# Softmax by quarters inside the recurrent loop, ten expert units a search round, late loads one per round

### What is the reference?

```python
def cell(h, x):
    gi = x @ W_ih + b_ih
    gh = h @ W_hh + b_hh
    ...
    r = jax.nn.sigmoid(i_r + h_r)
    z = jax.nn.sigmoid(i_z + h_z)
    n = jnp.tanh(i_n + r * h_n)
    h_new = (1.0 - z) * n + z * h
...
logits = xf @ router_w + router_b
S = jax.nn.softmax(logits, axis=-1)
G, idx = jax.lax.top_k(S.T, k)          # k = 4096 / 16 = 256
out = jnp.einsum('ekh,hd->ekd', xf[idx], expert_w) + expert_b
y = zeros.at[idx.reshape(-1)].add((G[..., None] * out).reshape(-1, h))
return x + y
```

### Which lines change?

The softmax of a quarter of the tokens (64 steps) is done within the next quarter of the loop: seven small VectorE operations after seven of its steps, and the Exp on ScalarE after an eighth. Only the last quarter is left after the loop. Scores, keys and their transposed copy get buffers of their own, for which two x tiles fewer fit (XS 16). The first half of the last router product no longer waits for the whole last state. The search rounds have 10 expert units instead of 9 and the softmax 20 instead of 28. The expert weights are loaded in four parts after steps 4 to 7, and the late x tiles one after each search round's sum. The last `half_h` is dropped.

```diff
-    XS = 18
+    XS = 16
+    SOFT_AT, EXP_AT = [4, 5, 6, 12, 13, 14, 15], 7
...
-    LAST_UNITS, SOFTMAX_UNITS, ROUND_UNITS, SHORT_UNITS = [3, 6, 6, 6], 28, 9, 4
+    LAST_UNITS, SOFTMAX_UNITS, ROUND_UNITS, SHORT_UNITS = [3, 6, 6, 6], 20, 10, 4
...
-            sp.dma_start(we[:, :, :], expert_w.rearrange("(k p) d -> p k d", p=P)).then_inc(ffn_w_loaded, 16)
...
+                if n == 2:
+                    for k in range(K):
+                        sp.wait_ge(h_ready[1], 4 + k)
+                        sp.dma_start(we[:, k, :], expert_w[k * P:(k + 1) * P, :]).then_inc(ffn_w_loaded, 16)
...
             for n in range(XS, NT):
+                if n > XS:
+                    sp.wait_ge(cnt_all, n - XS)
                 load_xs(n)
...
+            def exp_scores(g):
+                act.wait_ge(shifted, g + 1)
+                nc.scalar.activation(scores, scores, ACT.Exp).then_inc(soft_exp, 1)
...
+                if t % (2 * QUAD * TT) == EXP_AT and t >= 2 * QUAD * TT:
+                    exp_scores(t // (2 * QUAD * TT) - 1)
...
                 g, hi = quad // 2, quad % 2
+                if hi == 0 and g:
+                    pe.wait_ge(log_taken, g)
                 for kc in range(K):
+                    if quad == NT // QUAD - 1 and kc % KH == 0:
+                        pe.wait_ge(h_ready[kc // KH], T)
...
             expert(2)
-            pe.wait_ge(h_ready[1], T)
             router(NT // QUAD - 1)
...
+            def soften(g, i):
+                cols = slice(g * P, (g + 1) * P)
+                def by_row(of):
+                    return of[:, :].unsqueeze(2).broadcast_to([P, P // NE, NE])
+                if chain:
+                    dve.wait_ge(soft, chain)
+                if i == 0:
+                    dve.wait_ge(log_done, 2 * g + 2)
+                    V.transpose(by_token_scores[:, :], log_ps[:, g, :]).then_inc(log_taken, 1)
+                if i == 1:
+                    dve.wait_ge(log_taken, g + 1)
+                    mark(V.tensor_reduce(row[:, :], scores, AX.X, ALU.max))
+                if i == 2:
+                    V.tensor_tensor(scores, scores, by_row(row), ALU.subtract).then_inc(shifted, 1)
+                if i == 3:
+                    dve.wait_ge(soft_exp, g + 1)
+                    mark(V.tensor_reduce(row[:, :], scores, AX.X, ALU.add))
+                if i == 4:
+                    mark(V.reciprocal(row_inv[:, :], row[:, :]))
+                if i == 5:
+                    mark(V.tensor_tensor(scores, scores, by_row(row_inv), ALU.mult))
+                if i == 6:
+                    link(V.transpose(Sc[:, cols], by_token_scores[:, :]))
+                    V.tensor_copy(upper[:, cols], S_halves[:, cols, 1]).then_inc(key_ready, 1)
...
+                quarter, at = divmod(t, 2 * QUAD * TT)
+                if quarter and at in SOFT_AT:
+                    soften(quarter - 1, SOFT_AT.index(at))
+            for i in range(len(SOFT_AT)):
+                soften(NG - 1, i)
+            dve.wait_ge(key_ready, NG)
...
-            link(V.transpose(logits_T, log_ps[:, :, :]))
-            link(V.tensor_reduce(row[:, :], scores, AX.X, ALU.max))
...
```

More of the change, by code:

```diff
@@ L69, in gru_expert_choice_kernel @@
     OUT_ORDER = [next(psum_tiles if i in PSUM_PLACES else stored_tiles) for i in range(NT)]
-    FFN_LOADS = (4 + NI) * 16
+    FFN_LOADS = (3 + NI + K) * 16
     X_DMAS = J * S * 16
@@ L144, in gru_expert_choice_kernel @@
         free = [wih[:, c // G, c % G, :] for c in range(G * K)]
-        Sc, chosen, above, tie, prefix, rank, zeros_w = (free[c] for c in range(7))
-        upper, lower = (free[7].bitcast(U16)[:, c * D:(c + 1) * D] for c in range(2))
+        chosen, above, tie, prefix, rank = (free[c] for c in range(5))
+        lower = free[7].bitcast(U16)[:, 0:D]
         junk = [free[9].bitcast(U16)[:, 0:D], free[10].bitcast(U16)[:, 0:D], free[11].bitcast(U16)[:, 0:D]]
-        logits_T = free[8]
-        scores = logits_T.rearrange("p (n e) -> p n e", e=NE)
+        scores_by_expert = sb("scores_by_expert", [P, D])
+        Sc = scores_by_expert[:, :]
+        upper_bits = sb("upper_bits", [P, D], U16)
+        upper = upper_bits[:, :]
+        by_token_scores = sb("by_token_scores", [P, P])
+        scores = by_token_scores[:, :].rearrange("p (n e) -> p n e", e=NE)
         same_expert = sb("same_expert", [P, P], F16)
@@ L153, in gru_expert_choice_kernel @@
         group_of = sb("group_of", [P, NI])
-        row = sb("row", [P, D // NE])
-        row_inv = sb("row_inv", [P, D // NE])
+        row = sb("row", [P, P // NE])
+        row_inv = sb("row_inv", [P, P // NE])
         thr_upper = sb("thr_upper", [P, 1])
@@ L242, in gru_expert_choice_kernel @@
         soft = sem("soft")
+        log_taken = sem("log_taken")
         soft_exp = sem("soft_exp")
@@ L457, in _ @@
             preset_ffn(IN_LOOP + 5)
-            act.wait_ge(shifted, 1)
-            nc.scalar.activation(scores, scores, ACT.Exp).then_inc(soft_exp, 1)
+            exp_scores(NG - 1)
             def count_third(r, key):
@@ L467, in _ @@
                 if r == 1 or r == UPPER_ROUNDS + 1:
-                    act.wait_ge(key_ready, 1 if r == 1 else 2)
+                    act.wait_ge(key_ready, NG if r == 1 else NG + 1)
                 count_third(r, upper if r <= UPPER_ROUNDS else lower)
@@ L836, in step, with mark, link @@
                 dve.wait_ge(h_ready[1], t + 1)
-                V.tensor_scalar(half_h[:, :, :], by_chunk, 0.5, None, ALU.mult).then_inc(half_h_ready, 1)
+                if t + 1 < T:
+                    V.tensor_scalar(half_h[:, :, :], by_chunk, 0.5, None, ALU.mult).then_inc(half_h_ready, 1)
+            chain = 0
+            def mark(ins):
+                nonlocal chain
+                chain += 1
+                ins.then_inc(soft, 1)
+                return chain
+            def link(ins):
+                mark(ins)
+                dve.wait_ge(soft, chain)
@@ new lines, in _, with start_search @@
+            S_halves = Sc.bitcast(U16).rearrange("p (n two) -> p n two", two=2)
+            def start_search(thr_part, rounds):
+                V.memset(thr_part[:, :], 0.0)
+                for c in range(3):
+                    unit = float(1 << 2 * rounds - 2)
+                    V.memset(steps[:, 0, c:c + 1], (unit, 2 * unit, -3 * unit)[c])
+                    V.memset(steps[:, 0, 3 + c:4 + c], (unit, unit, -unit)[c])
+                    last = V.memset(cand[:, c:c + 1], (unit, 2 * unit, 0.5 - 3 * unit)[c])
+                last.then_inc(cand_ready, 1)
@@ L839, in _ @@
+            V.memset(target[:, 0:2], float(CAP))
+            V.memset(target[:, 2:3], float(2 * CAP - B * T))
+            start_search(thr_upper, UPPER_ROUNDS)
             for t in range(T):
@@ L841, in _ @@
                 step(t)
-                if t == TT:
+                if t == 2 * TT:
                     dve.wait_ge(ffn_w_loaded, FFN_LOADS)
@@ L941, in refine @@
                 prepare(thr_part, new, turned)
-            dve.wait_ge(key_ready, 1)
             count(upper)
@@ L963, in _ @@
             V.tensor_scalar(target[:, 2:3], cnt_ps[:, 0:1], -2.0, float(2 * CAP - B * T), ALU.mult, ALU.add)
-            dve.wait_ge(key_ready, 2)
+            dve.wait_ge(key_ready, NG + 1)
             count(lower)
@@ L978, in _ @@
             S_by_token = Sc.rearrange("p (g b t) -> p b g t", g=NG, b=B)
[L979 to L984, removed]
             V.tensor_scalar(above, Sc, thr[:, :], None, ALU.is_gt, ALU.add, accum_out=cnt[:, 0:1]).then_inc(cnt_own, 1)
@@ L989, in _ @@
             V.tensor_reduce(R[:, :], tie.rearrange("p (s t) -> p s t", s=SEG), AX.X, ALU.add).then_inc(R_ready, 1)
-            prefix_set = mark(V.tensor_tensor_scan(prefix, tie, zeros_w, 0.0, ALU.add, ALU.add))
+            prefix_set = mark(V.tensor_tensor_scan(prefix, tie, zeros16[:, :], 0.0, ALU.add, ALU.add))
             dve.wait_ge(cnt_all, ALL_ROUNDS + 2)
```

### Where does the old version spend its time?

How to read it: one execution, slowest core, us unless ns; L and a number is a source line. 1 busy time by engine, 2 the same in 40 slices (tenths; PEclk the granted TensorE clock), 3 DMA queues, 4 the chain that set the end, 5 groups by cost and what they waited for, 6 DMA issues and landing times.

```text
span 1118.0 us, 61876 instructions
## 1 busy us (share of the span) xinstructions
PE 1099.6 (98%) x27307; PEld 904.6 (81%) x27307; DVE 836.9 (75%) x4504; ACT 407.2 (36%) x1618; POOL 7.0 (1%) x31
## 2 busy tenths in 40 slices
PE   8999999999999999999999999999999999999898
PEld 5778888888888888888888888888888888888772
DVE  5777777777777777777777777777777777776786
ACT  2333333343333333333433433333433334333340
POOL 2000000000000000000000000000000000000000
PEclk9999999999999999999999999999999999999999
DMA  6311111001111111001100000000000000001318
GB/s 250 88 22 22 23 22 23 12 15 21 22 23 22 23 22 23 7 19 22 23 13 14 13 13 13 8 9 13 13 13 13 13 13 4 4 3 52 87 31 274
DMA packets 80258, 36.85 MB, mean 33 GB/s; under 512 B 69987, under 2 KB 69987, under 8 KB 79990
## 3 DMA queue, kind: packets, MB, share of 16 engines
q1 hardware_dynamic: 77648, 28.66, 10.7%
q10 hardware_dynamic: 2342, 4.24, 1.1%
HBM read 24.49 MB, written 8.39 MB: 29 GB/s over the span
## 4 chain that ended last, share of the span: by engine, by line
PE 94%; DVE 3%; DMA 1%; issue 1%; SPq 0%; ACT 0%; DVEq 0%
PE gates L567 59%; PE gates L504 25%; PE ffn_ps L610 5%; PE gates L610 4%; DMA whh<-in_L_cond_W_hh 1%; PE log_ps L619 1%; DVE wih L908 0%; DVE u L794 0%; PE log_ps L691 0%; SPq L275 0%; ACT th L396 0%; DVE zT L801 0%; DVE tok L819 0%; SPq L278 0%; DVE z_h L806 0%
## 5 line engine op out<-in xcount | busy, mean ns | idle before, releaser
L567 PE MATMUL gates<-whh,tok 128*16 128x192 f32 x16384 | 714.0, 326 | 4.9 <-DVE tok L819 2.5
L567 PEld LDWEIGHTS gates<-whh,tok 128*16 128x16 f32 x16384 | 558.9, 124 | 111.2 <-DVE tok L819 4.6
L396 ACT ACTIVATE th<-gates 128x128 f32<-128x128 f32 x512 | 140.2, 274 | 340.9 <-PE gates L567 340.9
L794 DVE SCALAR_TENSOR_TENSOR u<-th,gates 128x64 f32<-128x64 f32 x512 | 113.4, 221 | 198.8 <-ACT th L396 198.8
L401 ACT ACTIVATE n_t<-v 128x64 f32<-128x64 f32 x512 | 131.6, 257 | 277.5 <-DVE v L798 277.5
L504 PE MATMUL gates<-wih,xS 128*32 128x192 f32 x3024 | 146.0, 326 | 0.0
L810 DVE STREAM_TRANSPOSE nT<-n_t 128x64 f32<-128x64 f32 x512 | 123.7, 242 | 0.0
L801 DVE STREAM_TRANSPOSE zT<-th 128x64 f32<-128x64 f32 x512 | 121.5, 237 | 0.0
L798 DVE SCALAR_TENSOR_TENSOR v<-u,gates 128x64 f32<-128x64 f32 x512 | 112.9, 221 | 8.8
L504 PEld LDWEIGHTS gates<-wih,xS 128*32 128x32 f32 x3024 | 98.3, 110 | 22.8
L819 DVE SCALAR_TENSOR_TENSOR tok<-new_n,z_h 128x32 f32<-128x32 f32 x512 | 109.8, 214 | 8.7
(11 more groups left out here) (134 smaller groups left out, 526.8 us busy)
## 6 DMA issues: line engine op xcount, KB each, us to landing
x_in<-in_x SPq DMA_DIRECT2D x248, 32.0 KB, 2.1
xs<-in_x SPq DMA_DIRECT2D x18, 256.0 KB, 3.6
out<-tok SPq DMA_DIRECT2D x16, 256.0 KB, 3.8
out<-tok ACTq DMA_DIRECT2D x16, 256.0 KB, 3.8
wih<-in_L_cond_W_ih SPq DMA_DIRECT2D x4, 768.0 KB, 7.2
whh<-in_L_cond_W_hh SPq DMA_DIRECT2D x4, 768.0 KB, 13.7
whh<-in_x SPq DMA_DIRECT2D x12, 256.0 KB, 5.9
we<-in_L_ffn_expert_w SPq DMA_DIRECT2D x1, 1024.0 KB, 5.2
```

The costliest lines, as they stand in the source:

```text
L396: nc.scalar.activation(th[a][:, :, :].rearrange("p g c -> p (g c)"), gates[t // S % PAIRS][a][:, R_:HN], ACT.Tanh, scale=0.5).then_inc(th_ ...
L567: mm = nc.tensor.matmul(gates[t // S % PAIRS][a][Q * j:Q * j + rows, R_:GC].rearrange("b (g k c) -> b g k c", g=G, k=KH), columns, by_tile ...
L794: V.scalar_tensor_tensor(u[a][:, :], th[a][:, 0, :], 1.0, ps[a][:, HN:GC], ALU.add, ALU.mult).then_inc(u_ready[a], 1)
```

### What were the times without the change?

| | before |
|---|---|
| device time, median of 3 (lowest, highest) | 1116.22 us (1114.98, 1118.48) |
| profiled execution: time, span | 1120.15 us, 1118.0 us |
| TensorE matmul busy | 1099.6 us (98%) |
| VectorE busy | 836.9 us (75%) |
| ScalarE busy | 407.2 us (36%) |
| mean granted TensorE clock | 0.995 |
| chain of waits | TensorE 94%, VectorE 3%, DMA 1%, issue 1% |
| TensorE idle before recurrent products (L567), whole run | 4.9 us |
| data read, written | 24.49 MB, 8.39 MB |

### Did it help?

Run time went down by 0.56%.

| | before | after |
|---|---|---|
| device time, median of 6 runs each (lowest, highest) | 1117.79 us (1114.98, 1119.45) | 1111.3 us (1108.32, 1113.95) |
| profiled execution: time, span | 1120.15, 1118.0 us | 1113.21, 1111.1 us |
| TensorE, VectorE, ScalarE busy | 1099.6, 836.9, 407.2 us | 1096.1, 838.6, 407.3 us |
| mean granted TensorE clock | 0.995 | 0.996 |

The ratio after to before is 0.9944, 95% interval [0.9927, 0.9961]: 6.3 us less, by 4.4 to 8.2 us.

The account below looks back on a forecast made before the run. The prediction took TensorE, busy 98% of the span, to bound the kernel. Its terms summed as 5.1 + 0.5 + 0.3 - 0.5 = 5.4 us, taking 1116.2 to 1110.8 us, range 1107.5 to 1114.5.

Parts of the forecast that it names:

- The holes of 0.6 and 3.1 us and 1.4 us of slow clock: In the search, behind fourteen late x loads queued at once: TensorE standstills and slow matmuls all go, 5.1 us.
- The 13 records that the prediction counted as slow: Expert matmuls before the 56 slow ones in the search, counted with them as about 1.4 us of slow clock.
- its 56: Expert matmuls after the search's holes: 2.89 us, 52 ns each, where 72 take 2.17 us, 30 ns each, later.
- The shorter softmax itself brings nothing on TensorE, as it was filled with units: Softmax after the loop: shortening it gains TensorE nothing, since expert units filled it; 28 become 20.
- Ten units cover VectorE's round, 0.5 us: Search rounds: ten units, about 2.4 us, cover VectorE's round, which nine just fail to do; about 0.5 us gained.
- TensorE's work is fixed: Expert layer: units moved between softmax, search rounds and tail cost nothing by themselves.
- The router product that starts before the last half state: At the loop's end: the last router product starts before the last half state, gaining 0.3 us.
- 0.5 us off for the loop: In the loop: 21 added VectorE operations of about 0.25 us mostly disappear in idle time; 0.5 us deducted.
- The three Exp cost no table load: ScalarE in the loop: Exp ran with no table load ahead of it, so three more cost no reload.
- The strongest way to slower: Spread loads delay instructions by the same total, 24 loop operations each hold up the recurrence 0.25 us: 1122 us; slower 0.07.
- The tail moves as a whole: Tail: DMA engines are full, but weights and last tiles both come about 5 us earlier, so all of it shifts.

### Why was the prediction right, and where its steps missed?

The prediction said 1110.8 us, 5.4 us less, and 1111.3 us was measured, 6.3 us less by the ratio. The total held, in part by luck: of its terms some were too large and some were missing, and they cancelled.

The main cause of the measured gain is, as far as these runs tell, the one it named. The late x tiles, put on the queue in one burst at the loop's end, held back TensorE's instructions. Spreading only these loads made the old kernel 5.8 us faster (1113.83 against 1119.22 us, ratio 0.9948, interval [0.9929, 0.9967]). Leaving them out altogether gave about the same (1113.4 us, ratio 0.9944) and left no hole put down to issue between loop and weights. Putting the burst back into the changed kernel brought holes of 0.77 and 3.58 us back, with matmuls at 60 ns a record in place of 30, and 1114.35 us against 1111.22 us for the changed kernel with spread loads and the units of before, measured in the same series. In all eight profiles each of the 20 holes put down to issue ended 2.2 to 2.8 us after a packet on the instruction queue had started, and in the burst that packet came late: none started from 1033.3 to 1040.7 us, where without the loads one started at 1035.8 us.

How much of the 6.3 us the spreading makes is less certain. With the burst put back, the changed kernel was still 5.3 us faster than the one before (interval 3.5 to 7.2 us), and 5.8 and 5.3 us are together far more than the whole. The traces give the spreading 4.3 us in the old kernel and 2.0 to 4.4 us in the changed one, the softmax in the loop 1.4 us, the expert weights 1.2 us and the router 0.5 us. The 4.3 us lie inside the interval of the spreading alone (3.7 to 7.9 us); the other 3.1 us reach the interval of the change without the spreading only with the 1.7 us of the tail's clock, told below, which no edit is shown to bring.

- The holes of 0.6 and 3.1 us and 1.4 us of slow clock, "all this should go", 5.1 us: nearly right for the burst, wrong for what replaces it. With the late loads left out, the stretch from the last router product to the weights is 4.9 us shorter, but not of these terms: the first hole cost nothing, as the first count came 8.63 us after the router product with and without it; the round with the second hole was 3.42 us longer, and the next, at the slow clock, 1.55 us. The 13 records that the prediction counted as slow were hardly so (0.63 us); the 16 behind its 56 were (1.10 us, where 16 take 0.62 us elsewhere). With the loads one a round, the changed kernel's profile still had 2.2 us of holes, one of 1.16 us, and gained 3.4 us there. The other profiles of kernels with spread loads show less (0.20 us with the loads spread alone in the old kernel, about 1 us in two profiles of the new one), so the remainder differs from profile to profile.
- "The shorter softmax itself brings nothing on TensorE, as it was filled with units": this step failed. Once the holes are gone, the old softmax keeps TensorE waiting 1.43 us for the first count, in all three profiles of kernels with the softmax after the loop and no burst of loads. With 28 units and the softmax in the loop that wait is gone. Before the change the 0.57 us hole lay over the same wait, so the trace showed it as 0.46 us only. With the two load edits alone (late loads spread, expert weights in four parts) the kernel took 1113.4 us; with the softmax, router and buffers of the change added, at the same 28 and 9 units, 1111.22 us; 1.4 us of softmax and 0.5 us of router fit the difference of 2.2 us, though the two intervals overlap.
- "Ten units cover VectorE's round, 0.5 us": not borne out. With nine units a round in the changed kernel the time was 1111.22 us, no worse than the 1111.3 us with ten. TensorE's work is fixed, as the prediction said; moving it gained nothing that can be measured.
- The router product that starts before the last half state: 0.3 us predicted, 0.46 us in the marks of the two traces.
- "0.5 us off for the loop": too dear, and counted on 21 VectorE operations where there are 24. From the recurrent product at 40 us to the last one the kernel before took 984.25 us and the changed one 984.17 us, so the 24 VectorE operations and three Exp cost TensorE nothing that shows. The three Exp cost no table load, as predicted: the trace has one, as before. The strongest way to slower, loads that delay instructions as much as ever and each operation holding up the recurrence, did not happen.
- Missing: the expert weights. One load of 1024 KB near 31 us caused the same kind of hole at 38 us (0.83 us put down to issue, 1.2 us in all), and four loads of 256 KB did not. The hole was there in all four profiles with the one load, and in none of the four with the parts, where the packet of instructions came about 2 us earlier. Whether the parts or their later time did it was not tried. In the times it is not resolved: the changed kernel with the one load had ratio 0.9946, the change 0.9944, and adding the parts to the spread loads of the old kernel moved 0.9948 to 0.9953, each within the other's interval.
- Missing: TensorE's clock in the tail, after the last search. In the kernel before, the first 120 records after the weights took 14.14 us, with a granted clock of 0.66 from 1085 to 1090 us; the changed kernel had 1.00 there, which makes 1.7 us of its profile's 6.8. It is not shown that the change caused this: four of the eight profiles had the slow stretch (before, loads spread alone, both load edits, and the change with one weight load), four did not. TensorE's wait before the weights product was 1.05 to 1.27 us in the slow ones and 0.78 to 1.27 us in the others. What decides is open. Over all runs the clock goes with the burst: the mean granted clock was 0.9945 in the kernel before (31 runs) and 0.9947 with the burst put back (9 runs), but 0.9957 to 0.9963 in the changed kernel with either split of units, and in the old kernel with its late loads spread or left out (25 runs).
- "The tail moves as a whole": held. From the last matmul's end to the end of the span it was 5.07 us before and 5.01 us after.

### What carries over to other kernels?

A hole of a saturated engine that the profile puts down to issue, while the DMA engines are full, is worth a look at the instruction queue: see whether a packet there starts a fixed time before each hole ends (here 2.2 to 2.8 us). Loads that nothing needs soon can be asked for one at a time, by a semaphore of the work that runs anyway. A hole can lie on top of another wait, so ask what ends last once it is gone before calling the rest worthless. Small operations fit into the idle time of an engine off the critical path, here 24 of them at no cost to TensorE that shows.

### What did the runs show of the hardware?

Instructions share the DMA engines with data: 3.51 MB of them came in 214 packets of a queue of their own during the run. With 94.6% of the engines' time taken by loads, two instruction packets came in 14 us where three came without the loads, and TensorE stood for 0.57 and 3.07 us. It went on 2.2 to 2.8 us after a packet had started, in all 20 such holes. From 31 to 39 us, with one load of 1024 KB beside two of 256 KB and ten of 32 KB (78.4% of the engines' time), TensorE stood for 0.83 us; and in the changed kernel's search, with single loads of 256 KB, one a round of 2.4 us or more, there were still holes of up to 1.16 us. A standstill of 3.07 us (3.58 us with the burst put back) was followed by 4 us at a mean granted clock of 0.57 (0.58), one of 1.16 us was not (1.00 just after it).
